# Expert rows sorted on TensorE and copied by the sync engine; aggregation in halves instead of thirds past group twelve

### Which function is being tuned?

```python
x = x + segment_sum(layernorm(x)[src] * edge_weight[:, None], dst, 12500) @ W.T + b
h = layernorm(x)
probs = softmax(h @ gate_w + gate_b); idx = argmax(probs); prb = probs[idx]
pos = rank of the node among the nodes of its expert;  kept = pos < 1954   # ceil(1.25 * 12500 / 8)
y = relu(h @ w1[idx] + b1[idx]) @ w2[idx] + b2[idx]        # w1 256x1024, w2 1024x256
x = x + nan_to_num(y * prb * kept)
```

### What was edited?

- Past group twelve and up to the last group but one, a group is cut in halves of 9 and 8 columns in place of 6, 6 and 5. The ring of gathered columns then has 3 buffers of 9 in place of 4 of 6. The slots stay three per group, and one of the three has no aggregation.
- For 94 of the 98 node tiles, VectorE builds a permutation matrix, TensorE sorts the tile's 128 rows by expert with it, ScalarE copies them from PSUM and stores them to a small buffer in DRAM, and the sync engine copies eight blocks of 128 rows, one per expert, from there to the ends of the eight queues. A block's surplus rows are overwritten by the next tile's. GpSimd scatters only the last four tiles.
- Some events move in the order: `turn_node` to the end of its slot, `logits` one slot later. The lists of the later groups are made in pieces during the raw stage, and the scratch of the dynamic DMAs is set to 8192 bytes.

```diff
+    third, half = -(-group // 3), -(-group // 2)
+    ring = max(RING * third, HALVES * half)
...
+        if RAW_GROUPS <= g < tiles - 1:
+            parts = [(q, q * half, min(half, group - q * half)) for q in range(2)]
+        else:
+            parts = [(q, q * third, min(third, group - q * third)) for q in range(3)]
...
         if stage[4] is not None and stage[4] != c - 1:
             events.append(("rb", stage[4]))
-        if stage[2] is not None:
-            events.append(("tn", stage[2]))
+        if stage[6] is not None and stage[6] < c - 1:
+            events.append(("cp", stage[6]))
+        if stage[3] is not None:
+            events.append(("lg", stage[3]))
...
-        if stage[2] is not None:
-            events.append(("lg", stage[2]))
...
-        events.append(("turn", t))
-        events.append(("add", t))
+        if k is not None:
+            events.append(("turn", k))
+            events.append(("add", k))
+        if stage[4] is not None and stage[4] < c - 1:
+            events.append(("pm", stage[4]))
...
+        if stage[2] is not None:
+            events.append(("tn", stage[2]))
...
+            def copy_rows(n):
+                sp.wait_ge(s_route, n + 1)
+                ends, starts = (nc.values_load_multi_w_load_instructions(
+                    ends_i[0:1, n % ENDS, half * E8:(half + 1) * E8], ...
+                if n:
+                    scattered(sp, n - 1)
+                sp.wait_ge(s_bounce, 16 * (n + 1))
+                for e in range(E8):
+                    sp.dma_start(hbuf[bass.ds(ends[e], P), :], tiles_by_expert[bass.ds(starts[e], P), :]
+                                 ).then_inc(s_scat[n % 2], 16)
...
-                for j in range(SUBS[q]):
-                    if t >= RAW + RING and j == SUBS[q] // 2:
-                        pool.wait_ge(s_added, t - RING + 1)
+                for j in range(chunk.size):
+                    if k >= RAW + HALVES and j == 3:
+                        pool.wait_ge(s_added, k - HALVES + 1)
+                    if k >= RAW + HALVES and j == 6:
+                        pool.wait_ge(*summed(k - HALVES + 1))
...
                 for n in routed.get(t, ()):
-                    if n < NT - 3:
+                    if COPIED <= n < NT - 3:
                         scatter(n)
...
+            def tile_rows(n):
+                act.wait_ge(s_moved, n + 1)
+                if n:
+                    act.wait_ge(s_bounce, 16 * n)
+                nc.scalar.copy(srow[:, :], ps[:, TR, 0:ROW]).then_inc(s_sorted, 1)
+                act.wait_ge(s_sorted, n + 1)
+                if n >= BOUNCES:
+                    scattered(act, n - BOUNCES)
+                first = n % BOUNCES * 2 * P
+                act.dma_start(tiles_by_expert[first:first + P, :], srow[:, :]).then_inc(s_bounce, 16)
...
+                if n < COPIED:
+                    nc.tensor.matmul(bank[:, D + 3 * E8:D + 4 * E8], ones[0:r, :], rt[0:r, own(n), 4 * E8:5 * E8],
+                                     start=True, stop=True)
...
+            def move_rows(n):
+                pe.wait_ge(s_route, n + 1)
+                nc.tensor.matmul(ps[:, TR, 0:ROW], perm[:, :], xrow[:, n % XBUFS, :], start=True, stop=True
+                                 ).then_inc(s_moved, 1)
...
+                if n < COPIED:
+                    link.mark(dve.tensor_scalar(eqr, rank8, best, None, ALU.is_lt))
...
+                if n < COPIED:
+                    inner, start = sc[:, 0, 5:6], sc[:, 0, 6:7]
+                    link.mark(dve.tensor_tensor(ends_i[0:1, n % ENDS, 0:E8], seen[0:1, :], qrow[0:1, :], ALU.add))
+                    link.mark(dve.tensor_scalar(ends_i[0:1, n % ENDS, E8:2 * E8], bank[0:1, D + 3 * E8:D + 4 * E8],
+                                                float(n % BOUNCES * 2 * P), None, ALU.add))
+                    link.mark(dve.scalar_tensor_tensor(out=l8, in0=bank[:, D + 3 * E8:D + 4 * E8], scalar=1.0,
+                                                       in1=choice, op0=ALU.mult, op1=ALU.mult, accum_out=start))
+                    link.mark(dve.scalar_tensor_tensor(out=eqr, in0=bank[:, D + E8:D + 2 * E8], scalar=1.0,
+                                                       in1=choice, op0=ALU.mult, op1=ALU.mult, accum_out=inner))
+                    link.wait()
...
+                if n < COPIED:
+                    dve.tensor_scalar(perm[:, :], iota[:, 0:P], start, inner, ALU.subtract, ALU.is_equal
+                                      ).then_inc(s_route, 1)
+                    return
...
-    nc = bacc.Bacc("TRN2", target_bir_lowering=False, num_devices=1)
+    nc = bacc.Bacc("TRN2", target_bir_lowering=False, num_devices=1, dynamic_dma_scratch_size=8192)
```

More of the change, by code:

```diff
@@ L1 @@
+from collections import namedtuple
 from contextlib import ExitStack
@@ L27 @@
 RING = 4
+HALVES = 3
 PADS = 128
@@ L36 @@
 FLAG_AT = 6
+BOUNCES = 2
+ENDS = 4
 CHECKS = 8
+PIECES = 5
 DVE_ZERO = 11000
@@ L70, in visits_after, with schedule_of @@
     return min(n + 1 - slack, turn + 1 - lag + -(-5 * (n - turn) // 4))
-def schedule_of(tiles, experts, tokens, real):
+def schedule_of(tiles, experts, tokens, chunks):
     thirds = 3 * tiles
-    assert real == thirds - 1
+    real = thirds - 1
+    chunk_at = {chunk.slot: k for k, chunk in enumerate(chunks)}
+    assert real - 1 in chunk_at and thirds - 3 in chunk_at and max(chunk_at) == real - 1
     raw = 3 * RAW_GROUPS
@@ L108, in schedule_of @@
     for t in range(-2, real - 1):
-        if t >= 0:
-            events.append(("mm", t))
+        k = chunk_at.get(t)
+        events.append(("slot", t))
+        if k is not None:
+            events.append(("mm", k))
         if t == thirds - 3:
@@ L131, in schedule_of @@
             continue
-        stage = [starts.get(t - s) for s in range(5)]
+        stage = [starts.get(t - s) for s in range(7)]
         for v, at in queue:
@@ L202, in schedule_of @@
     first, second = queue[0][0], queue[1][0]
-    events += [("mm", real - 1), ("tn", c)]
+    final = len(chunks) - 1
+    events += [("slot", real - 1), ("mm", final), ("tn", c)]
     once("hl", first)
     once("hn", first)
-    events += [("turn", real - 1), ("add", real - 1), ("lg", c)]
+    events += [("turn", final), ("add", final), ("lg", c)]
     once("tf", first)
@@ L253, in schedule_of @@
     assert not first and not second and not rows
+    assert [n for kind, *n in order if kind == "cp"] == [[n] for n in range(c - 1)]
     turned = sum(kind == "th" for kind, *_ in order)
-    closing = order.index(("mm", real - 1))
+    closing = order.index(("mm", final))
     pending = min(v for i, (kind, v) in enumerate((e + (0,))[:2] for e in order) if kind == "z" and i > closing)
@@ L267, in gnn_moe_kernel @@
     HALF = FC // 2
-    NT, G, SUBS, NC, QUEUE, QUARTERS, REAL = (sizes[q] for q in (
-        "tiles", "group", "subs", "columns", "queue", "quarters", "real"))
-    T = 3 * NT
+    NT, G, CHUNKS, RCOLS, NC, QUEUE, REAL_COLS = (sizes[q] for q in (
+        "tiles", "group", "chunks", "ring", "columns", "queue", "edge_tiles"))
+    T = len(CHUNKS)
     COLS = NT * G
-    OFF = [0, SUBS[0], SUBS[0] + SUBS[1]]
-    QOFF = [[OFF[q] + sum(QUARTERS[q][:h]) for h in range(4)] for q in range(3)]
+    LONGEST = max(c.size for c in CHUNKS)
     LAST_ROWS = N - (NT - 1) * P
@@ L429, in gnn_moe_kernel @@
         s_padrow, s_pads = sem("s_padrow"), sem("s_pads")
+        s_put = [sem(f"s_put{u}") for u in range(2)]
+        s_moved, s_sorted, s_bounce = sem("s_moved"), sem("s_sorted"), sem("s_bounce")
         s_plan = sem("s_plan")
@@ L482, in rows_of, with arrived, summed, column @@
             return LAST_ROWS if n == NT - 1 else P
[L484 to L494, removed]
+        def arrived(k):
+            return s_msg[CHUNKS[k].buffer], CHUNKS[k].arrived
+        def summed(k):
+            return s_mm[CHUNKS[k].buffer], CHUNKS[k].used
+        def column(k):
+            return CHUNKS[k].group * G + CHUNKS[k].start
+        def quarter(k, h):
+            return sum(CHUNKS[k].quarters[:h])
+        def added_for(n):
+            return sum(c.group <= n + 1 for c in CHUNKS)
+        SPANS = [(0, 3, 0, RAW_GROUPS), (RAW, 2, RAW_GROUPS, NT - 1),
+                 (RAW + 2 * (NT - 1 - RAW_GROUPS), T - RAW - 2 * (NT - 1 - RAW_GROUPS), NT - 1, NT)]
         def ln_tiles(b):
@@ L564, in _ @@
                 sp.dma_start(dst, source).then_inc(s_gate, 16)
+            for b in range(BOUNCES):
+                sp.dma_start(tiles_by_expert[(2 * b + 1) * P:(2 * b + 2) * P, :], pads).then_inc(s_gate, 16)
             for b in range(LN_BUFS, BATCHES):
@@ L608, in weights2 @@
                              cond=keep < 1).then_inc(s_w2[v % 2], 16)
+            def copy_rows(n):
+                sp.wait_ge(s_route, n + 1)
+                ends, starts = (nc.values_load_multi_w_load_instructions(
+                    ends_i[0:1, n % ENDS, half * E8:(half + 1) * E8], engines=[mybir.EngineType.SP], min_val=0,
```

(73 more changed lines are left out.)

213 lines of the change are left out of this document (118 added, 95 removed).

### Where does the old version spend its time?

One profiled execution on the slowest core, in us unless ns is written; L12 is line 12 of the kernel. 1 busy time (PEld: TensorE's weight loads), 2 busy tenths in 40 slices (PEclk: granted clock), 3 DMA queues, 4 the chain that ended last, 5 costly groups with the idle time before them and its releaser, 6 DMA issues.

```text
span 2928.2 us, 33176 instructions
## 1 busy us (share of the span) xinstructions
PE 1945.3 (66%) x9784; PEld 1244.7 (43%) x9784; DVE 1223.3 (42%) x6012; ACT 993.8 (34%) x1932; POOL 1783.1 (61%) x1868
## 2 busy tenths in 40 slices
PE   2333345556767777767766767766876777777777
PEld 1111223333545544444444444434544544545676
DVE  7765233234444444334334334334444434435332
ACT  6665222223333333323323323233333333334111
POOL 6666666666565566666666666666666666564444
PEclk9999965556998888888788888888888888888888
DMA  6564333334443343434334343434344344444456
GB/s 216 183 205 154 88 94 96 97 124 127 125 126 122 122 160 99 127 98 155 95 98 157 96 159 94 159 100 133 123 162 129 99 160 131 144 140 137 148 180 223
DMA packets 139626, 394.11 MB, mean 135 GB/s; under 512 B 36117, under 2 KB 62741, under 8 KB 128806
## 3 DMA queue, kind: packets, MB, share of 16 engines
q0 software_dynamic: 89472, 243.63, 27.8%
q1 hardware_dynamic: 46276, 135.53, 13.3%
q10 hardware_dynamic: 3698, 12.80, 1.1%
HBM read 496.09 MB, written 40.76 MB: 183 GB/s over the span
## 4 chain that ended last, share of the span: by engine, by line
PE 34%; another core or an unknown queue 30%; DVE 15%; ACT 12%; issue 8%; DMA 1%; DVEq 0%; ACTq 0%; SPq 0%; POOL 0%; POOLq 0%
PE ps L1016 11%; PE ps L904 6%; PE ps L986 4%; PE ps L913 3%; PE ps L995 3%; ACT L745 2%; DVE hmid L1355 2%; PE ps L1004 2%; ACT L800 2%; PE ps L944 2%; ACT pairs L786 1%; DVE aggT L1229 1%; ACT hmid L818 1%; PE ps L955 1%
## 5 line engine op out<-in xcount | busy, mean ns | idle before, releaser
L660 POOL DMA_INDIRECT msg<-normed,src_sb x1457 | 1387.5, 952 | 858.2 <-issue 400.8
L1229 DVE TENSOR_TENSOR aggT<-aggT,ps 128x192 f32 x293 | 103.8, 354 | 1093.4 <-PE ps L913 523.0
L1016 PE MATMUL ps<-wsl,hmid 128*128 128x256 f32 x1680 | 457.5, 431 | 110.9 <-ACT hmid L823 58.8
L904 PE MATMUL ps<-msg,onehot 128*32 128x256 f32 x3322 | 442.4, 511 | 84.1 <-issue 56.4
L1016 PEld LDWEIGHTS ps<-wsl,hmid 128*128 128x128 f32 x1680 | 357.3, 219 | 215.8 <-issue 138.7
L913 PE MATMUL ps<-shift,pairs 128*128 128x96 f32 x1172 | 239.4, 337 | 273.4 <-ACT pairs L786 210.5
L786 ACT COPY pairs<-ps 128x256 f32<-128x256 f32 x293 | 108.6, 371 | 847.7 <-remote 538.1
L986 PE MATMUL ps<-wsl,hTf 128*128 128x512 f32 x680 | 364.9, 686 | 8.8 <-issue 4.6
L913 PEld LDWEIGHTS ps<-shift,pairs 128*128 128x128 f32 x1172 | 191.6, 232 | 339.4 <-ACT pairs L786 254.7
L660 POOL DMA_INDIRECT msg<-in_x,src_sb x204 | 196.6, 964 | 105.0 <-issue 55.1
L823 ACT ACTIVATE hmid<-hmid 128x512 f32<-128x512 f32 x210 | 131.3, 630 | 380.4 <-DVE hmid L1355 363.4
(11 more groups left out here) (135 smaller groups left out, 2473.9 us busy)
## 6 DMA issues: line engine op xcount, KB each, us to landing
wsl<-in_wsecond SPq DMA_DIRECT2D x105, 1152.0 KB
wsl<-in_wfirst SPq DMA_DIRECT2D x105, 1028.0 KB
msg<-normed,src_sb POOLq DMA_INDIRECT x1457
xrow<-in_x SPq DMA_DIRECT2D x97, 128.0 KB
wsl<-in_x SPq DMA_DIRECT2D x24, 512.0 KB
normed<-wsl ACTq DMA_DIRECT2D x24, 512.0 KB
hin<-rows_by_expert SPq DMA_DIRECT2D x89, 130.0 KB
msg<-in_x,src_sb POOLq DMA_INDIRECT x204
```

Of the source, the lines that this page charges most:

```text
L660: pool.indirect_dma_start(out=msg[:, m + j, :], out_offset=None, in_=x if t < RAW else ln_dram, in_offset=bass.IndirectOffsetOnAxis(ap=src ...
L904: last = nc.tensor.matmul(ps[h * QWIN:(h + 1) * QWIN, t % 2, 0:D], onehot[:, j, :], msg[:, j, :], start=i == 0, stop=i == QUARTERS[q][h] - 1)
L1016: last = nc.tensor.matmul(ps[:, Y, 0:D], hmid[:, c, :], w2_at(v % 2)[:, c, :], start=c == 0, stop=c == FC - 1)
L1229: dve.tensor_tensor(columns, columns, ps[:, t % 2, D:D + KD * TWIN].rearrange("p (k c) -> p k c", k=KD), ALU.add).then_inc(s_added, 1)
```

### How long did it take before?

| | |
|---|---|
| time, median of 3 runs (lowest, highest) | 2911.55 us (2909.9, 2916.16) |
| the profiled execution: its own time, its span | 2930.05 us, 2928.2 us |
| granted TensorE clock over the span | 0.832 of full speed |
| busy share PE, DVE, ACT, POOL | 66%, 42%, 34%, 61% |
| the chain that ended last, by engine | PE 34%, unknown 30%, DVE 15%, ACT 12%, issue 8% |
| scatters to the queues (L686, POOL) | 98, 980 ns each |

### What did the forecast say?

TensorE was taken to bound the cycle of 27.5 us: -1.2 - 0.5 + 0.8 + 0.4 = -0.5 us, -42 us over 85 cycles, and some 5 us less at the start, gave 2864 us, range 2770 to 2965.

### Did it help?

Run time went up by 2.2%.

The change made the kernel slower by 2.2%: 2980.99 us against 2914.16 us, ratio 1.0215, 95% interval 1.0184 to 1.0247.

The account below looks back on a forecast made before the run.

Parts of the forecast that it names:

- room is there: DMA engines: eight blocks per cycle, 2.1 MB or 77 GB/s, fit beside 127 GB/s at a share of 0.41.
- The saved leg: TensorE, per cycle: one of three legs of pair copy, turn and add goes, saving 1.2 us.
- 0.5 us in the aggregation: Aggregation: as many columns in two runs instead of three, saving an estimated 0.5 us per cycle in starts and uneven quarters.
- The first 5 us: Before the first group: less list work there, saving some 5 us once.
- GpSimd's time without the scatter: GpSimd, per cycle: the removed scatter, 0.98 us and its gap, only lengthens its wait for VectorE's adds.
- the sorting matmul: TensorE, per cycle: sorting over 260 columns adds about 0.8 us.
- the hole that TensorE had ahead of the turn of the expert rows: TensorE's 3.1 us wait per cycle for ScalarE, which waits for VectorE's node statistics; the added VectorE work precedes it.
- the routing chain: VectorE, ahead of the node statistics: about seven added operations, 1.4 us per cycle, half hidden, net put at 0.4 us.
- A regular cycle: Repeated 27.5 us work per group past the twelfth, some 85 times; forecast to shorten by 0.5 us each.
- The slower way that was named: VectorE's chain lands in the hole, copies hold back weights and expert rows: 1 us per cycle, 2997 us; chance slower 0.35.

### Why was the prediction wrong?

Forecast was 2864 us, measured were 2981 us, 2.2% over the kernel before, outside the range.

**Main cause: the bytes of the eight block copies per node tile.** Each tile's 128 rows leave as eight blocks of 128 rows, 1.06 MB read and 1.06 MB written, 100 MB each way over the kernel. The ratios here are to the kernel before on the same chip. The same copies between two unused buffers, put into the kernel before with nothing else changed, made it 1.4% slower (ratio 1.0142, 1.0083 to 1.02); put into the kernel with halves and GpSimd's scatter, they took its ratio from 0.9971 to 1.0134. In the other direction, the change with its copies cut from 128 to 48 rows stood at 1.0078 (1.0043 to 1.0112), and uncut at 1.0205 on that chip (1.0153 by the median without its longest run) and at 1.0215 on the chip of the result.

**The step that failed: "room is there" on the DMA engines.** The reckoning took a busy share of 0.41 and put the new bytes at nothing. The share did rise only to 0.54, and the gathers, which run two legs ahead, were not late: worked out from the times of their descriptors and of the matmuls that use them, a run of gathers lands some 2.1 us after the last is issued (1.5 before) and 18 us ahead of its use (medians, 600 to 2600 us). Even so the bytes cost 40 to 46 us (1.4 to 1.6% of some 2,880 us). An engine that is free half of the time says that the bytes fit, not that they are without effect. "HBM Reference" of the Trainium skill, section "Specifications (TRN2)", puts a core streaming alone at about 425 GB/s, bounded by its 16 DMA engines. The 166 GB/s of the stretch, 205 if a copy's bytes are counted both ways, are far below that, so the page's bound too would have let the bytes pass. The number of copies and the sync engine's issuing do not explain what the cut to 48 rows gave back, as both were the same there.

Through what the bytes lengthen the time stays open. Beside the unneeded copies TensorE waited longer for results that ScalarE copies out of PSUM (152.6 us in 600 for pair copies with halves, 111.7 without the copies), but no time was lost in that stretch (1200 to 1800 us). Both kernels with halves and unneeded copies lost theirs up to the 36th node tile (748.9 and 756.2 us from the first tile, 707.7 without the copies) and none from there to the last (1577.1 and 1570.6 us, against 1580.0). In the change itself TensorE's wait for pair copies was shorter (52.3 us) than with copies of 48 rows (74.2 us), and the tiles up to the 36th took 723.7 us against 731.9, so its own profiles do not show where its bytes cost. A lower granted clock does not explain it: over the whole run it was 0.810 to 0.819 with halves and unneeded copies and 0.804 to 0.814 without the copies.

**The saved leg was sized nearly right as work and wrong as time.** Cutting a group in halves was to save 1.2 us for a copy, a turn and an add, and 0.5 us in the aggregation, 1.7 us in each of 85 cycles. With the halves, the moved events and the new lists, and GpSimd's scatter kept, TensorE's busy time fell by 1.3 us per cycle, but the kernel gained 0.3% (ratio 0.9971, 0.9941 to 1.0001), some 8 us or 0.1 us per cycle. Against the forecast this miss is larger than that of the bytes: 145 us were counted on, and 8 came. TensorE then waited 111.7 us in 600 for pair copies, against 10.1 before, with single waits up to 7.6 us. The prediction took TensorE's busy time for the cycle's; the cycle is a ring of TensorE, ScalarE and VectorE, and work taken out of one of them left a wait. The granted clock in the stretch was 0.78 against 0.82. By TensorE's records it was busy at the lower of the clock's two levels (1.2 GHz) for 6.9 us per cycle, against 7.8 before (1000 to 2500 us), so the lower mean lay in its waits and is not what ate the leg.

**The first 5 us were not saved.** The lists made later were to shorten the start by 5 us; the first node tile came 6.6 us later in the profile (357.8 against 351.2 us). In the other profiles it came at 349.8 to 356.6 us with the new lists and at 355.7 us with the old ones, so no gain shows.

**What held.** GpSimd's time without the scatter went into waits, as forecast (241.5 us idle ahead of gathers in 600 us, against 219.5). The added work of VectorE and the sorting matmul nearly fitted the hole that TensorE had ahead of the turn of the expert rows: the matmul was 1.25 us (2 × 624 ns) rather than 0.8, the routing chain grew by 0.63 us (1.40 against 0.77 us) rather than 1.4, and the hole is 3.2 us in two parts against 3.1 in one. A regular cycle became shorter, 26.4 us against 27.5, by even more than forecast; the time went in irregular cycles of 28 to 37 us between them, above all in nodes 72 to 97, where 663.3 us stand against 628.4. That is one execution: in the profile of the change on a chip that is 1.7% faster these nodes took 624.5 us.

**The slower way that was named** ended at 2997 us. That this lies near the measured time is luck, as the road was another. It had VectorE's chain grow the hole, which it did not, and the copies hold back weights and expert rows on their shared queue. The loads were not late: beside the unneeded copies the expert rows landed 2.0 us after their issue, as without them, and lay ready for 12.7 us (median), and the weights landed 11 us and more ahead of their use. In the change itself the expert rows landed after 2.3 us and lay ready for 10.5. With the copies issued from ScalarE's queue, which carries no weights, the kernel was at 1.0095, against 1.0134 from the sync engine's queue; the issues held ScalarE for 4.9 us a tile, so this pair by itself would not have settled it. "DMA: Bandwidth & Descriptors" of the Trainium skill, section "Issuing engines are not separate DMA queues", says that DMAs run on the same 16 engines and interleave whichever engine starts them. That both runs lost time agrees.

**What is left.** Halves and bytes make 1.0134 (1.0093 to 1.0174); the change on the same chip took 1.0205 (1.0153 to 1.0257). The intervals overlap; if the 0.7 points between are real, they would belong to the sort, the store and their waits, which were not taken apart. With thirds the sorted path with its bytes took 1.0084 (1.0066 to 1.0101), less than the bytes alone in the kernel before on another chip, 1.0142 (1.0083 to 1.02). Whether the new order or the freed GpSimd gives something back there was not isolated, and these intervals overlap too.

### What carries over to other kernels?

Before a scattered write is replaced by padded block copies, price the padding as traffic: here 1,024 rows moved for 128, and 1.06 MB each way per 27 us cost more than the halves gave, at a DMA share of about one half. Copies that nobody needs, added to the kernel as it is, give an estimate of that price in one run, before the path is written (here 1.4%; cutting the real copies gave back 0.8 to 1.4 points, by the runs compared). And where engines pass work round in a ring, a leg that is dropped is to be counted by what its neighbours then wait for: 1.3 us of TensorE's work per cycle brought 0.1 us.

### What did the runs show of the hardware?

A chain of tiny, linked VectorE operations, which plans the next expert block and takes 1.5 us from its first start to its last in the kernel before, was stretched in many cycles of the kernels with the sorted path; in one cycle of the change these starts were at 1516.08 and 1526.18 us. The waits of its last operation, 1000 to 2500 us (us in total, times, longest), in the change, then with thirds and the sorted path, then in the kernel before:

```profile
DVE state L1508 <- remote: 54.3, 16, 5.3
DVE state L1508 <- DVE pl L1505: 15.1, 18, 1.4
DVE state L1508 <- issue: 9.2, 2, 4.6
```

```profile
DVE state L1502 <- remote: 79.2, 29, 4.2
```

```profile
DVE state L1348 <- DVE pl L1345: 6.3, 8, 1.2
```

This operation needs what those just ahead of it on VectorE wrote, and by the record the last of these had ended 4.6 us before it in that cycle. There the semaphore updates of the trace come some 0.7 us apart or twice that (for one semaphore 1518.26, 1518.97, 1520.39, 1521.12, 1522.57, 1524.00 us), and later several within 0.07 us of each other. The waits of this operation in the 1500 us add up to 78.6 us in the change and 6.7 in the kernel before. With the unneeded copies and no sorted path they were 2.7 us (halves, copies from the sync engine), 5.6 (halves, from ScalarE) and 10.9 (kernel before with the copies), so the bytes alone do not do it; whether the store of the sorted rows does was not tried.

In the kernels with halves the granted clock from 1500 to 2100 us was 0.78 to 0.81, in those with thirds 0.82 to 0.84, though TensorE had less work with the halves alone (403.46 us busy in this stretch against 432.35 before). The matmuls of the first expert layer started at the lower level of the clock in 52 to 56% of the cases with halves and in 27 to 30% with thirds (1000 to 2500 us), and took 835 to 851 ns on average against 707 to 718.
